# A new order of TensorE and ScalarE within a step of a decoder layer, and context norms of two tiles at a time

### What does this kernel compute?

```python
# attention, q and k through elu + 1; the cumulative sums run over the 128 tokens of a sequence
kv = jnp.einsum('blhd,blhe->blhde', k, v)
out = jnp.einsum('blhd,blhde->blhe', q, jnp.cumsum(kv, axis=1))
out = out / jnp.clip(jnp.einsum('blhd,blhd->blh', q, jnp.cumsum(k, axis=1)), 1e-06, None)[..., None]
x = _layernorm(x + out.reshape(b, l, HIDDEN) @ Wo.T)
# cross
v = jnp.einsum('bsd,hd->bsh', x, Wv) + bv          # H = 64
t = jnp.einsum('bsd,hd->bsh', ctx_768, Wt) + bt    # TD = 96
dots = jnp.einsum('bih,bjh->bij', v, t)
denom = jnp.maximum(vn[:, :, None] * tn[:, None, :], EPS)   # vn, tn: norms of v and t
x = _layernorm(x + dots / denom)
# experts: top 2 of 8 by softmax(x @ gate_w), h = gelu(x w1 + b1), y = h w2 + b2, weighted sum
x = _layernorm(x + out)
```

### Which lines change?

Within a step TensorE issues the first cumulative product ahead of the turns of x2 and x1, the second ahead of the cross projection, the projection of the next pair ahead of the dots, and the third ahead of the output projection. ScalarE reads QKV (now in two parts, `qk_out` and `ev_out`) ahead of the cosine scale, the copy of oT and the high halves of w1. The context's projection writes its result twice, to partitions 0 to 63 and 64 to 127 (`wt` and `bt` are loaded twice), the squares of the second half of the tokens go to the upper partitions, and one matmul with a two-column mask (`halves`) gives the squared norms of two tiles. The rows are spread by a matmul whose weights are one column of `itn`, read 128 times with stride zero, against the identity; the transpose of `itn`, its copy on ScalarE, and the 16 x 2048 mask `pick` are gone. The renamed semaphores are left out here.

```diff
...
         wo = sb("wo", [P, P])
         wxv = sb("wxv", [P, XH])
         bv = sb("bv", [XH, 1])
-        wt = sb("wt", [CD, XH])
-        bt = sb("bt", [XH, 1])
+        wt = sb("wt", [CD, 2 * XH])
+        bt = sb("bt", [2 * XH, 1])
         gw = sb("gw", [P, EXPERTS])
         ctx_sb = sb("ctx_sb", [CD, T])
         w1_raw = sb("w1_raw", [P, EXPERTS * FF])
...
         base_ei = sb("base_ei", [P, EXPERTS], I32)
         iota_ji = sb("iota_ji", [P, SLOTS], I32)
         returns = sb("returns", [P, TILES, TOP], I32)
-        pick = sb("pick", [TILES, TILES, P])
+        halves = sb("halves", [P, 2])
         padding = sb("padding", [P, PADS, ROW])
 
         tT = sb("tT", [XH, T])
-        tsq = sb("tsq", [XH, T])
+        tsq = sb("tsq", [2 * XH, T // 2])
         tn2 = sb("tn2", [P, TILES])
         itn = sb("itn", [P, TILES])
-        itnT = sb("itnT", [TILES, P])
         itn_row = sb("itn_row", [P, T])
 
         xT_sb = [sb(f"xT_sb{p}", [P, 2 * P]) for p in range(2)]
...
         zsteps, mv3_ok, ve3_ok, rstd3_ok, nmr3_ok, o_ok, stored = (
             sem(n) for n in ("zsteps", "mv3_ok", "ve3_ok", "rstd3_ok", "nmr3_ok", "o_ok", "stored"))
 
-        CONSTS = 17
+        CONSTS = 18
         VCONSTS = 5
         SPLIT_AT = {1: range(0, EXPERTS // 2), 2: range(EXPERTS // 2, EXPERTS)}
-        W_LOADS, CTX_LOADS, BIG_LOADS = 4, 3, 3
+        W_LOADS, CTX_LOADS, BIG_LOADS = 4, 5, 3
         xT_dram = xT.rearrange("d (n c) -> d n c", c=2 * P)
         x_dram = x.rearrange("(n t p) d -> p n t d", t=2, p=P)
         fill_dram = x_rows[0:EXPERTS * CAP, :].rearrange("(e k p t) c -> p k e (t c)", e=EXPERTS, t=2, p=P)
...
                                pattern=[[1, P]], channel_multiplier=-1).then_inc(consts, 1)
             pool.affine_select(out=before[:, :], in_=before[:, :], compare_op=ALU.is_gt, fill=0.0, base=0,
                                pattern=[[1, P]], channel_multiplier=-1).then_inc(consts, 1)
-            pool.memset(pick[:, :, :], 1.0).then_inc(consts, 1)
+            pool.memset(halves[:, :], 1.0).then_inc(consts, 1)
             pool.memset(padding[:, :, :], 0.0).then_inc(consts, 1)
             pool.wait_ge(consts, 11)
-            pool.affine_select(out=pick[:, :, :], in_=pick[:, :, :], compare_op=ALU.is_equal, fill=0.0, base=0,
-                               pattern=[[1, TILES], [0, P]], channel_multiplier=-1).then_inc(consts, 1)
+            pool.affine_select(out=halves[:, 0:1], in_=halves[:, 0:1], compare_op=ALU.is_ge, fill=0.0, base=XH - 1,
+                               pattern=[[0, 1]], channel_multiplier=-1).then_inc(consts, 1)
+            pool.affine_select(out=halves[:, 1:2], in_=halves[:, 1:2], compare_op=ALU.is_ge, fill=0.0, base=-XH,
+                               pattern=[[0, 1]], channel_multiplier=1).then_inc(consts, 1)
             pool.iota(padding[:, :, :].rearrange("p (e t) c -> p e t c", t=2)[:, :, :, RETURN].bitcast(I32),
                       [[ET, EXPERTS], [1, 2]], base=TOP * T, channel_multiplier=2).then_inc(consts, 1)
             pool.iota(returns[:, :, :], [[P, TILES], [T, TOP]], base=0, channel_multiplier=1).then_inc(consts, 1)
...
             def ctx_project():
                 pe.wait_ge(ld_ctx, 16 * CTX_LOADS)
                 for c in range(T // 512):
-                    pe.matmul(bank[4 + c][0:XH, :], wt[:, :], ctx_sb[:, c * 512:(c + 1) * 512],
+                    pe.matmul(bank[4 + c][:, :], wt[:, :], ctx_sb[:, c * 512:(c + 1) * 512],
                               start=True, stop=True).then_inc(tproj, 1)
 
             def ctx_norms():
                 pe.wait_ge(tread, 2 * (T // 512))
-                for b in range(TILES):
-                    last = pe.matmul(GATE[:, b:b + 1], tsq[:, b * P:(b + 1) * P], ones[0:XH, 0:1], start=True, stop=True)
+                pe.wait_ge(consts, CONSTS)
+                for b in range(TILES // 2):
+                    last = pe.matmul(GATE[:, 2 * b:2 * b + 2], tsq[:, b * P:(b + 1) * P], halves[:, :], start=True, stop=True)
                 last.then_inc(tnorm, 1)
 
-            def ctx_turn():
+            def norm_of(b):
+
+                col = 2 * (b % (TILES // 2)) + b // (TILES // 2)
+                return itn[:, col:col + 1].broadcast_to([P, P])
+
+            def ctx_row(c):
                 pe.wait_ge(itn_ok, 1)
-                pe.wait_ge(consts, CONSTS)
-                pe.transpose(DOT[0:TILES, 0:P], itn[:, :], ident[:, :]).then_inc(itnT_ps, 1)
-
-            def ctx_row(c):
-                pe.wait_ge(itnT_ok, 1)
                 at_least(pe, itnrow_ok, c - 1)
                 for b in range(4):
-                    last = pe.matmul([DOT, GATE][c % 2][:, b * P:(b + 1) * P], pick[:, 4 * c + b, :], itnT[:, :],
+                    last = pe.matmul([DOT, GATE][c % 2][:, b * P:(b + 1) * P], norm_of(4 * c + b), ident[:, :],
                                      start=True, stop=True)
                 last.then_inc(itnrow_ps, 1)
 
...
                     cum_k(n, p)
                 if s2:
                     attend(n - 1, 0)
+                if s1:
+                    cum_kv(n, 0)
                 if s4:
                     turn_x2(n - 3, 1 - p)
                 if s3:
                     turn_x1(n - 2, p)
                 if s1:
-                    cum_kv(n, 0)
+                    cum_kv(n, 1)
                 if s3:
                     cross_v(n - 2, s4)
                 if s4:
                     gate(n - 3)
-                if at(n, 1):
-                    ctx_turn()
-                if s1:
-                    cum_kv(n, 1)
+                if s0:
+                    project(n + 1, 1 - p, h + p)
                 if s3:
                     cross_dots(n - 2)
                 if at(n, 1):
...
                     attend(n - 1, 1)
                 if at(n, 1):
                     ctx_row(1)
-                if s0:
-                    project(n + 1, 1 - p, h + p)
                 if at(n, 0):
                     ctx_norms()
+                if at(n, 1):
+                    ctx_row(2)
+                if s1:
+                    cum_kv(n, 2)
                 if s2:
                     out_proj(n - 1)
                 if s4:
                     positions(n - 3, 1 - p)
-                if at(n, 1):
-                    ctx_row(2)
-                if s1:
-                    cum_kv(n, 2)
                 if at(n, 1):
                     ctx_row(3)
                 if s1:
...
             act.dma_start(wqkv[:, :], w_qkvT).then_inc(ld_wqkv, 16)
             act.preload_act_table(ACT.Exp)
             act.dma_start(ctx_sb[:, :], ctxT).then_inc(ld_ctx, 16)
-            act.dma_start(wt[:, :], w_tT).then_inc(ld_ctx, 16)
-            act.dma_start(bt[:, :], b_t).then_inc(ld_ctx, 16)
+            for r in range(2):
+                act.dma_start(wt[:, r * XH:(r + 1) * XH], w_tT).then_inc(ld_ctx, 16)
+                act.dma_start(bt[r * XH:(r + 1) * XH, :], b_t).then_inc(ld_ctx, 16)
 
             def ctx_out():
                 act.wait_ge(ld_ctx, 16 * CTX_LOADS)
                 for c in range(T // 512):
                     act.wait_ge(tproj, c + 1)
                     cols = slice(c * 512, (c + 1) * 512)
-                    act.activation(tT[:, cols], bank[4 + c][0:XH, :], ACT.Identity, bias=bt[:, :]).then_inc(tread, 1)
-                    act.activation(tsq[:, cols], bank[4 + c][0:XH, :], ACT.Square, bias=bt[:, :]).then_inc(tread, 1)
-
-            def ctx_turned():
-                act.wait_ge(itnT_ps, 1)
-                act.activation(itnT[:, :], DOT[0:TILES, 0:P], ACT.Copy).then_inc(itnT_ok, 1)
+                    act.activation(tT[:, cols], bank[4 + c][0:XH, :], ACT.Identity, bias=bt[0:XH, :]).then_inc(tread, 1)
+                    rows, at_cols = slice(c // 2 * XH, (c // 2 + 1) * XH), slice(c % 2 * 512, (c % 2 + 1) * 512)
+                    act.activation(tsq[rows, at_cols], bank[4 + c][rows, :], ACT.Square, bias=bt[rows, :]).then_inc(tread, 1)
 
             def ctx_row_out(c):
                 act.wait_ge(itnrow_ps, c + 1)
                 act.activation(itn_row[:, c * 512:(c + 1) * 512], [DOT, GATE][c % 2][:, :], ACT.Copy).then_inc(itnrow_ok, 1)
 
-            def qkv_out(n):
+            def qk_out(n):
                 act.wait_ge(qkv_ps, n + 1)
                 at_least(act, phi_ok, n)
                 act.activation(n_qk[:, :, :], QKV[:, :, 0:2 * P], ACT.Relu, scale=-1.0).then_inc(neg_ok, 1)
                 act.activation(r_qk[:, :, :], QKV[:, :, 0:2 * P], ACT.Relu).then_inc(qkv_read, 1)
+
+            def ev_out(n):
                 act.wait_ge(neg_ok, n + 1)
                 act.activation(e_qk[:, :, :], n_qk[:, :, :], ACT.Exp, scale=-1.0).then_inc(qkv_read, 1)
                 at_least(act, kv_ok, 2 * n)
...
                 if s3:
                     x1T_out(n - 2)
                     v_out(n - 2)
+                if s0:
+                    qk_out(n + 1)
                 if s4:
                     gate_exp(n - 3)
+                if s0:
+                    ev_out(n + 1)
```

(10 more changed lines are left out.)

### What did one profiled run look like?

How to read it: one execution, slowest core, us unless ns; L and a number is a source line. 1 busy time by engine, 2 the same in 40 slices (tenths; PEclk the granted TensorE clock), 3 DMA queues, 4 the chain that set the end, 5 groups by cost and what they waited for, 6 DMA issues and landing times.

```text
span 255.9 us, 5402 instructions
## 1 busy us (share of the span) xinstructions
PE 198.3 (78%) x1314; PEld 146.5 (57%) x1315; DVE 146.4 (57%) x567; ACT 116.2 (45%) x281; POOL 130.3 (51%) x154
## 2 busy tenths in 40 slices
PE   2799999979697979796987699799999999920000
PEld 1237585636354545454755588789999999920000
DVE  0234787987978879796557663244433334322960
ACT  2456053844535353543752444545666655500171
POOL 8401301232758576664774675535555555570760
PEclk9997699999999999999999999999999999995555
DMA  6999929106080808070113222212222221116531
GB/s 179 329 314 323 330 73 317 38 28 204 23 250 10 255 8 251 14 230 1 62 35 87 81 75 84 85 42 85 86 73 84 83 79 59 40 51 190 154 106 51
DMA packets 31348, 31.17 MB, mean 122 GB/s; under 512 B 3216, under 2 KB 27792, under 8 KB 31232
## 3 DMA queue, kind: packets, MB, share of 16 engines
q1 hardware_dynamic: 26224, 23.66, 31.6%
q0 software_dynamic: 2528, 5.22, 5.8%
q10 hardware_dynamic: 2576, 2.06, 2.9%
HBM read 13.10 MB, written 16.78 MB: 117 GB/s over the span
## 4 chain that ended last, share of the span: by engine, by line
PE 38%; DVE 12%; POOL 11%; issue 9%; ACT 4%; DMA 2%; POOLq 1%; DVEq 1%; ACTq 0%
PE ps L827 15%; PE ps L811 4%; POOL x_rows L506 4%; PE ps L813 4%; PE ps L812 4%; POOL rstd L479 2%; PE ps L642 2%; PE ps L797 2%; PE ps L625 1%; ACT pay L931 1%; DMA y_in<-y_rows 1%; PE ps L633 1%; POOL rstd L572 1%; DVE st L1131 1%; POOL ivn L483 1%
## 5 line engine op out<-in xcount | busy, mean ns | idle before, releaser
L554 POOL DMA_INDIRECT y_rows<-prod,ridx x46 | 44.0, 957 | 33.8 <-DVE ridx L1426 26.2
L1021 ACT ACTIVATE g_sb<-ps,b_sb 128x256 f32<-128x256 f32 x92 | 36.0, 474 | 29.9 <-PE ps L813 29.9
L827 PE MATMUL ps<-w_sb,g_sb 128*128 x368 | 45.1, 276 | 0.0
L827 PEld LDWEIGHTS ps<-w_sb,g_sb 128*128 128x128 f32 x368 | 42.9, 192 | 0.7 <-issue 0.4
L506 POOL DMA_INDIRECT x_rows<-pay,rowi x32 | 35.3, 1102 | 11.6 <-issue 7.5
L1436 DVE TENSOR_TENSOR ysum<-ps,b_sb 128x256 f32<-128x256 f32 x23 | 9.8, 424 | 45.2 <-PE ps L827 45.2
L625 PE MATMUL ps<-kv,upto 128*128 128x512 f32 x64 | 34.6, 646 | 0.4 <-DVE kv L1083 0.4
L811 PE MATMUL ps<-xeT,w_hi 128*128 128x256 f16 x92 | 25.1, 273 | 3.9 <-DVE xeT L1420 1.5
L812 PE MATMUL ps<-xeT,w_hi 128*128 128x256 f16 x92 | 25.1, 273 | 0.0
L813 PE MATMUL ps<-xeT,w_lo 128*128 128x256 f16 x92 | 25.1, 273 | 0.0
L1117 DVE TENSOR_TENSOR prod<-qn,ps 128x512 f32<-128x512 f32 x32 | 21.6, 683 | 5.0 <-PE ps L625 3.8
(11 more groups left out here) (159 smaller groups left out, 369.9 us busy)
## 6 DMA issues: line engine op xcount, KB each, us to landing
x_rows<-padding SPq DMA_DIRECT2D x9, 1040.0 KB, 6.8
kv<-x_rows SPq DMA_DIRECT2D x23, 130.0 KB, 2.1
w_raw<-w_dram SPq DMA_DIRECT2D x1, 2048.0 KB, 9.6
xT_sb<-xT_dram SPq DMA_DIRECT2D x8, 128.0 KB, 3.6
x_sb<-x_dram SPq DMA_DIRECT2D x8, 128.0 KB, 2.8
x_all<-pay SPq DMA_DIRECT2D x8, 128.0 KB, 2.2
x_rows<-padding SPq DMA_DIRECT2D x1, 910.0 KB, 5.2
ctx_sb<-ctxT_dram ACTq DMA_DIRECT2D x1, 768.0 KB, 6.5
```

The lines of the kernel that those rows point to most:

```text
L554: pool.indirect_dma_start(y_rows, bass.IndirectOffsetOnAxis(ap=ridx[r][:, t:t + 1], axis=0), y_sb[r][:, t, :], None).then_inc(returned[r], 16)
L827: last = pe.matmul(y_bank(j, r)[:, t * P:(t + 1) * P], g, w2_sb[:, bass.ds(e * FF + f * P, P)], start=(f == 0), stop=(f == FC - 1))
L1021: act.activation(g_sb[r % 2][:, f * ET:(f + 1) * ET], h_bank(j, r)[f], ACT.Gelu, bias=b1_sb[:, bass.ds(e * FC + f, 1)], scale=1.0 / W1_SCA ...
```

### How long did it take before?

| | |
|---|---|
| time, median of 3 runs | 257.99 us (257.97 to 258.85) |
| the profiled execution's own time | 257.74 us |
| its span in the profile | 255.9 us |
| TensorE matmul busy | 198.3 us (78%) |
| VectorE busy | 146.4 us (57%) |
| GpSimd busy | 130.3 us (51%) |
| ScalarE busy | 116.2 us (45%) |

### What did the forecast say?

A cross-engine loop of about 13.4 us was taken to bound the pair steps. Steps plus 2 us, opening minus 2.5 at most and about 2 back in each of two steps, "together plus 1, less what overlaps": 259.8 us, range 255.5 to 262.5.

### What happened to the run time?

Change in run time: +4.6%.

The changed kernel is slower: 270.87 us median (269.82 to 271.35, 4 runs) against 258.42 us for the kernel before in the same comparison, a ratio of 1.0457 with a 95% interval of 1.0384 to 1.0529. In the experiments, on three chips, the kernel before had medians of 254.7 to 254.9 us. Some executions of a kernel are over 1.5% longer than its shortest ones, the medians hold them and the ratios leave them out, and the traces of the kernel before, of the first product alone moved and of the two runs with project alone moved are of such longer executions. The changed kernel itself was run only in the first comparison, so its 1.0457 and the ratios of the experiments come from different chips.

The account below looks back on a forecast made before the run.

Parts of the forecast that it names:

- plus 2 us for the steps: Pair steps: output projection about 0.7 us later in each of three steps, those bound by GpSimd's scatters unchanged; plus 2 us.
- minus 2.5, plus 2 and plus 2 for the opening: Opening: fewer norm matmuls and no norm turn, minus 2.5 us at most; delayed w1 copies, about 2 us back in each step.
- The neutral steps: Pair steps said to be bound by GpSimd's scatters, so that the new order would cost them nothing.
- The 0.15 us: Pair steps: features made earlier on GpSimd return about 0.15 us of the 0.9 us lost at the output projection.
- The other side: Whole kernel: TensorE regains full clock earlier, copies are hidden, steps stay neutral: 254.5 us; faster was given 0.28.

### Why was the prediction wrong?

The forecast was 259.8 us, slower by about 1.8 us at its base of 258 us. The kernel took 270.87 us, 4.6% more than before. The direction and the place (the pair steps and the opening) were right, the size was not. The sum does not come out either: plus 2 us for the steps, and minus 2.5, plus 2 and plus 2 for the opening, are plus 3.5, of which the forecast took 1.8 and put the rest down to overlap without a row for it. But 3.5 would have given only 261.5 us.

**The main cause.** The new order of TensorE and ScalarE within a step lengthens a loop across the engines that has little slack, from 13.45 us a step to 14.61 at the full clock: output projection, first norm, turn of x1, cross projection, dots, inverse norm, cosine scale, oT (the attention's output, which ScalarE copies for the output projection), output projection. The largest part is project moved ahead of the dots together with the reading of QKV moved ahead of oT on ScalarE: these two moves alone, beside the new norms, made the kernel 1.0465 times as long as before (1.0278 to 1.0653), as long as the whole change at 1.0457. With ScalarE's order left as it was, project's move alone made 1.0221 (1.0155 to 1.0288). ScalarE's order alone and the third product's move alone were not run. The new norms alone made 0.998, so the norms are not the cause. Of the 11.4 us between the two traces, 5.0 are the loop in four steps, 4.5 a lower granted clock (2.6 in these steps, 1.9 in the stage behind them) and 2.4 the opening up to the second output projection; the rest of the kernel is 0.5 shorter.

**How the loop grows.** Three segments of a step, in steps with a granted clock of 1.00:

| kernel | output projection to turn of x1 | turn to dots | dots to output projection | step |
|---|---|---|---|---|
| before | 6.64 | 3.32 | 3.49 | 13.45 |
| changed | 7.63 | 3.68 | 3.30 | 14.61 |
| changed, first product back | 6.64 | 4.62 | 3.30 | 14.56 |
| changed, project and ScalarE back | 7.52 | 2.74 | 4.17 | 14.43 |
| changed, these and the third product back | 7.80 | 2.74 | 3.48 | 14.02 |
| new norms, project ahead of the dots on TensorE | 6.54 | 4.62 | 3.27 | 14.43 |

In the first product's new place TensorE waits for its operand kv, which VectorE writes, 2.41 us, and the turn of x1, which has its operand, stands behind it: 1.0 us in the first segment. In the old place the product costs 0.9 us in the second one. Project adds 0.94 us to the second segment (3.68 for 2.74), 1.30 where it is moved alone (4.62 for 3.32), and out of the third it returns only 0.2 (3.27 for 3.49), because the output projection then waits for oT, which follows the dots through VectorE, GpSimd and ScalarE. If project goes back, the third product, now ahead of the output projection, is in the way instead: 4.17 us for 3.48. That is why taking back the first product alone left 1.043 and taking back project and ScalarE's order left 1.037, neither clear of the 1.0457 by its interval; with the third product back as well it was 1.017.

**The first product's wait: forecast rightly, but not the main cause.** It was forecast that the turn of x1 comes 0.7 us later; it came 1.0 us later. The product's move alone, in the kernel before, made 1.0096 times its time. The Trainium skill, page "TensorE: Matmul & The Clock Gate", section "The mechanism", says that matmuls start and end strictly in program order; the trace of the changed kernel agrees: the turn of x2, whose rows ScalarE had written by 104.4 us, started at 105.97, right behind the product that started at 105.01.

**The step that failed: "about 0.7 us in each of three steps; the steps that GpSimd's scatters bind are neutral: plus 2 us".** All five steps behind the first output projection lost, 9.0 us in all. The first of them belongs to the opening. In the other four, with the clock at 1.00 beside filler matmuls (24 small ones in each wait for kv, whose results nothing reads), the steps still took 58.57 us for 53.58, so the loop itself costs 5.0 us: 1.25 in each of four steps for the 0.7 in each of three that was forecast. The neutral steps were a misreading. In the kernel before, the chain of waits shows scatters and then "issue" ahead of the inverse norm (`ivn`); GpSimd's timeline shows the same gap as a wait for VectorE's `vn`, which itself waits for the dots. The row of the chain, and that of the timeline:

```profile
73.15 1.47 issue
...
74.66 0.72 POOL L483 TENSOR_TENSOR ivn<-vn,half 128x2 f32<-128x2 f32 x1 [1.51 <-DVE vn L1159]
```

GpSimd waited 1.06 to 1.51 us in this way in each of the four steps with scatters ahead of the inverse norm. So the scatters bound none of them, and the step above went from 13.70 us to 14.73 with the fillers. Only the last step was neutral, 13.18 us for 13.08; there is no project in it. The 0.15 us that the features of q and k, made earlier on GpSimd, were to return did not show: with the first product back the first segment is 6.64 us, as before.

**The clock was taken for a possible gain alone.** A lower granted clock was no term of the sum. Two steps of the changed kernel were granted 0.90 and 0.89 and took 16.30 and 15.90 us; with the fillers, at 1.00, they took 14.73 and 15.01: 2.5 us of the 2.6 that the four steps lost to it. The stage between the steps and the steady expert tiles was granted 0.88 for 1.00 before, and took 27.89 us for 25.98: another 1.9 us. The fillers kept the clock in the steps, but in the traced execution the following stage was granted 0.83, and the ratio was 1.0461 (1.0313 to 1.0608), with two executions near 264.3 us and two near 267.8. What sets in which stage the clock falls from one kernel to the next was not settled.

**The opening: mechanism right, sizes off.** The norms were forecast to return at most 2.5 us. In the trace with the new norms alone the first output projection came 5.2 us earlier (31.20 for 36.41); the stretch behind the norms, 24 to 31 us, was granted 0.60 in the kernel before and 1.00 there. In the changed kernel's trace the new order took 6.2 us back in the same place (37.40), and in the trace with fillers, which start only later, 4.6 (35.83); the 1.6 us between these two are not the order's alone, for project waited 1.92 us for its input from DRAM in the one and 0.49 in the other. The w1 copies behind the QKV readings were forecast at about 2 us in each of two steps. With the copies put first again, the first output projection came at 33.84 us, 2.0 us earlier than 35.83, and the step behind it was 0.8 us shorter: the first size was right, the second too large.

**The other side.** The faster outcome at 254.5 us needed the copies hidden, the steps neutral and the clock held. The new norms in the old order took 254.20 us where the kernel before took 254.88, which is no difference: even without the new order's loss, nothing measurable was to be had.

### What carries over to other kernels?

Where a step is a loop across engines, write down the segments between the operations that the loop passes through, and put each movable piece of work into the segment where its engine waits for another; a piece put into a wait ahead of a matmul that is ready, or ahead of one that another engine's chain hangs on, is paid for: here 0.9 to 1.3 us for pieces of 1.0 to 1.6. Undoing one move of several tells little when each of the others can take its place: run the suspect alone on the kernel before as well. And compare steps at the same granted clock before putting a difference down to the order, and compare two traces first where their code is the same: here such a stretch differed by 1.6 us.

### What did the runs show of the hardware?

- Thirty-two matmul passes of one column (4.24 us) were followed by a granted clock of 0.60 from 24 to 31 us, in both traces that have them (the kernel before, and with its first product moved). With sixteen of two columns (1.84 us) in their place, the same stretch was granted 1.00 in eight traces, and 0.82 in the changed kernel's, where TensorE waited 1.92 us for a transfer.
- A matmul whose weights are one column read 128 times with stride zero costs no more than one with a stored mask: eight passes took 1.06 us, against 1.15 with the mask.
- Four bursts of 24 small bfloat16 matmuls, 1.50 us each, in waits that were 1.5 to 2.4 us long without them, went with a clock of 1.00 in four steps that were granted 0.88 to 1.00 in the changed kernel. This rests on one trace of each.
